# One gather in 64 fetched row by row: by SyncE's and ScalarE's queues in place of GpSimd

## The chip, the cores and the metric

The kernel runs on one core of a Trainium2 chip. The metric is device time in microseconds (us), as a median over executions. The engines of the core are TensorE (PE in the profile, its weight loads PEld), VectorE (DVE), ScalarE (ACT), GpSimd (POOL) and SyncE (SP), each with its own instruction queue (PEq, SPq and so on in the rows). SyncE, ScalarE and GpSimd can issue DMAs.

## The reference

Two graph convolutions over 12500 nodes of 256 features, then a mixture of experts on every node:

```python
def gcn_conv(x, W, b, src, dst, n_nodes):
    ...
    norm = dinv[s] * dinv[d]
    xw = x @ W
    msg = xw[s] * norm[:, None]
    out = jax.ops.segment_sum(msg, d, num_segments=n_nodes)
    return out + b
...
out = relu(batch_norm(gcn_conv(layernorm(x), W1, b1, src, dst, N)))
out = batch_norm(gcn_conv(out, W2, b2, src, dst, N))
x = x + relu(out + layernorm(x))
x = x + ffn(layernorm(x))     # router, top 2 of 6 experts, three linear layers each
```

There are 212500 edges in `src` and `dst`, sorted by `dst`; the self loops that `gcn_conv` adds are handled apart.

## The kernel before

**The aggregation.** Each layer first writes scaled node rows to a table in DRAM (`t_dram[layer]`, 1 KB a row). The edges are cut into chunks of 128 (one a partition), eight chunks make a group of 1024 edges, eight groups a stride; there are 1661 chunks, 208 groups and 26 strides in a layer (the last stride has 61 chunks). For each chunk GpSimd issues one indirect DMA (line 697), which gathers the 128 rows of the edges' sources into one of 32 slots in `spare`; the row numbers stand in `idx_stage`, which ScalarE fills 16 chunks at a time from `srcidx` (line 823). Since `dst` is sorted, a group's targets lie in a window of 128 nodes: VectorE builds one-hot matrices of the targets (line 1221), and TensorE multiplies them with the gathered rows (line 1820) and so sums a group into PSUM. ScalarE keeps two groups' windows (`keep_two`, line 832), TensorE turns them (line 1718), and VectorE adds them to `acc` at the window's start (line 1238).

**The order.** `strides` lays out the loop of all engines: two rounds of four groups (`fours`) make a stride, and behind each stride one block of 448 nodes is multiplied by the weights (`lin`, line 1842), scaled by the root of the degree (line 1274), and given its bias by ScalarE (`add_bias`, line 845). The roots of the block come by a broadcast DMA into `dinv_now`, issued by SyncE in a loop over the strides (line 590) when the block before has been scaled. SyncE has nothing else to do during the gathers.

**What waits for what.** GpSimd waits at a group's first gather until `groups_used` says that the group four before it has been multiplied, and at each 16 chunks for `stage_ready`. TensorE waits for four gathers at a time, on the semaphores `got`. A gather's DMA adds 16 to its semaphore when it has landed.

**Other lines that the rows show.** Line 542 is a DMA of the first stage (x for the late blocks), with a register address on the DRAM side and on the SBUF side, ahead of which stands line 539's DMA. Lines 533 and 534 load the window starts, 533 into one partition. Lines 655 and 657 are the expert tiles: a register load (TENSOR_LOAD), a check of its bounds, and a DMA at that address; lines 488 and 489 are the same for the fill of the regions, issued by SyncE and ScalarE together. Line 1234 is VectorE's register load of a window start. Line 742 is the scatter of the routed rows, by indirect DMA.

Of the kernel before, what the change touches and what calls it, by code (L numbers as in the profile page):

```python
# [17 lines left out]
P = 128  # L18
# [15 lines left out]
STAGE_BUFS = 4  # L34
BIG = float(1 << 20)
# [42 lines left out]
def gnn_moe(nc, N, E, x, src, dst, W1, b1, W2, b2, gamma1, beta1, gamma2, beta2,  # L78
# [44 lines left out]
    assert 0 <= DEAD < QUAD  # L123
# [9 lines left out]
    with ExitStack() as ctx:  # L133
# [86 lines left out]
        dinv_now, dinv_last = spare[:, dinv_at:dinv_at + CH], [spare[:, dinv_at + n * CH:dinv_at + (n + 1) * CH] for n in (1, 2)]  # L220
        lin_tmps = [rbuf[:, u, :, :].rearrange("p b f -> p (b f)")[:, 0:KH * CH].rearrange("p (k n) -> p k n", k=KH) for u in range(2)]
# [105 lines left out]
        def w_of(u, x, m, k, n0, n1):  # L327
# [5 lines left out]
        experts_in = sem("experts_in")  # L333
        edges_in, consts_in, w_row, dn_in, router_in = sem("edges_in"), sem("consts_in"), sem("w_row"), sem("dn_in"), sem("router_in")
# [3 lines left out]
        edges_ready, dst_turned, dst_kept = sem("edges_ready"), sem("dst_turned"), sem("dst_kept")  # L338
        rel_ready, tables_turned, tables_ready, src_kept = sem("rel_ready"), sem("tables_turned"), sem("tables_ready"), sem("src_kept")
        dinv_in, dinv_last_in, dinv_part = sem("dinv_in"), sem("dinv_last_in"), sems("dinv_part", 3)  # L340
        deg_onehot, deg_summed, dinv_ready = sem("deg_onehot"), sem("deg_summed"), sem("dinv_ready")
        base_ready, deg_total, deg_checked, deg_flag, deg_kept, dg_turned = [
            sem(n) for n in ("base_ready", "deg_total", "deg_checked", "deg_flag", "deg_kept", "dg_turned")]
        high_ready = sem("high_ready")
        dn_turned, root_wanted, root_done = sem("dn_turned"), sem("root_wanted"), sem("root_done")
# [35 lines left out]
        NCONST = 2 + 6  # L381
# [4 lines left out]
        DINV_WAITS = [0, 4, 4]  # L386
# [41 lines left out]
        def strides(eng, fours, finish, begin=None):  # L428


            per = STRIDE // RING
            assert per == 2

            def groups(g, at, upto):
                hold(eng)
                for i in range(at, upto):
                    fours(g * per + i, i % 2)

            def both(g, t):
                if begin:  # L440
                    begin(t, g * STRIDE + LEAD)
                finish(t)

            def stride(g, t):
                groups(g, 0, per)
# [7 lines left out]
            groups(CATCH, 0, per // 2)  # L453
            both(CATCH, CATCH - 1)
            groups(CATCH, per // 2, per)
            both(CATCH, CATCH)
            with eng.Fori(CATCH + 1, STRIDES - 1) as g:
                stride(g, g)
            groups(STRIDES - 1, 0, per // 2)
            both(STRIDES - 1, STRIDES - 1)  # L460
            groups(STRIDES - 1, per // 2, per)
# [57 lines left out]
        def _(sp):  # L519
            sp.dma_start(dst_i, dst.rearrange("(t q e) -> q t e", q=P, e=GE)).then_inc(edges_in, 16)  # L520
            sp.dma_start(src_i, src.rearrange("(t q e) -> q t e", q=P, e=GE)).then_inc(edges_in, 16)
            for n, w in enumerate((W1, W2)):
                sp.dma_start(wconv[:, n, :, :], w.rearrange("(k p) n -> p k n", p=P)).then_inc(consts_in, 16)
# [75 lines left out]
            sp.wait_ge(v_turned, NCH)  # L599
            dinv_load(L1)  # L600

            sp.wait_ge(agg_done, 1)
            for n, (t0, t1) in enumerate(DINV_PARTS):
                if t1 == NCH:
                    sp.wait_ge(lin_scaled[L1], NCH)
                sp.dma_start(dinv_all[:, t0 * CH:t1 * CH], dinv_row[:, t0 * CH:t1 * CH].to_broadcast([P, (t1 - t0) * CH])).then_inc(dinv_part[n], 16)
# [6 lines left out]
            dinv_load(L2)  # L613

# [52 lines left out]
        def _(pool):  # L667
# [100 lines left out]
        def _(act):  # L768

            act.wait_ge(dst_turned, 1)  # L770
# [43 lines left out]
            def aggregate(layer):  # L814
# [19 lines left out]
                def fours(i, par):  # L834
# [18 lines left out]
                for n in range(3):  # L853
                    put_indices(n, n)
                with act.If(bad == 0):
# [3 lines left out]
                with act.Else():  # L859
                    with act.Fori(0, NG // (2 * RING)) as i:  # L860
                        for par in range(2):
                            for n in range(PER_ROUND):
                                next_indices(i * 2 + par, par, n)
                    with act.Fori(0, NCH) as t:
# [208 lines left out]
        def _(dve):  # L1073
# [4 lines left out]
            dve.memset(ring[:, 0:], 0.0)  # L1078
# [35 lines left out]
            dve.wait_ge(dst_turned, 1)  # L1114
            for n in range(NT):
                last = dve.tensor_scalar(dst_f[:, n, :], dst_f[:, n, :], wlo[:, n:n + 1], None, ALU.subtract)
            last.then_inc(rel_ready, 1)
# [10 lines left out]
            dve.wait_ge(tables_turned, 1)  # L1128
# [62 lines left out]
            dve.wait_ge(dg_turned, 1)  # L1191
# [20 lines left out]
            def aggregate(run):  # L1212
# [71 lines left out]
                def fours(i, par):  # L1284
# [53 lines left out]
            dve.wait_ge(dn_turned, 1)  # L1338
# [36 lines left out]
            def scale_and_copy(t, q):  # L1375
                for n in (1, 2):
                    if isinstance(t, int) and t + 1 == DINV_WAITS[n]:
                        dve.wait_ge(dinv_part[n], 16)
# [336 lines left out]
        def _(pe):  # L1715
# [14 lines left out]
            turn_table(src_f, NT).then_inc(dst_turned, 1)  # L1730
            pe.wait_ge(rel_ready, 1)
# [55 lines left out]
            last.then_inc(dg_turned, 1)  # L1787
# [5 lines left out]
            def aggregate(run):  # L1793

                def product(j, s):
                    for k in range(KH):
                        last = pe.matmul(ps[:, k, 0:GWIN], slots[:, s, k * P:(k + 1) * P], onehot_gen[:, j, :],
# [3 lines left out]
                def landed(s, use):  # L1801
                    dead_so_far = DEAD * (run + (isinstance(use, int) and use == NG // RING - 1)) if s == SLOTS - QUAD else 0
                    if s % QUAD == 0:
                        pe.wait_ge(got[s // QUAD], 16 * QUAD * (use + run * (NG // RING) + 1) - 16 * dead_so_far)
# [9 lines left out]
                def fast(i, q):  # L1814
# [11 lines left out]
                def general(i, q):  # L1826
                    g = i * RING + q

                    for j in range(CPG):
                        landed(q * CPG + j, i)  # L1830
                    hold(pe)
                    with pe.Fori(0, NW) as k:
# [3 lines left out]
                        for j in range(CPG):  # L1836
                            last = product(j, q * CPG + j)
# [22 lines left out]
                def fours(i, par):  # L1860
                    for q in range(RING):
                        fast(i, q)
# [17 lines left out]
                with pe.Else():  # L1880
                    with pe.Fori(0, NG // RING - 1) as i:
                        for q in range(RING):
                            general(i, q)
                    for q in range(RING):
                        general(NG // RING - 1, q)
# [6 lines left out]
            turn(ps[0:RB, 7, 0:NBLK], dn[:, :]).then_inc(dn_turned, 1)  # L1892
# [203 lines left out]
```

## Time and profile before

| | |
|---|---|
| median of 3 runs | 5367.39 us (5365.68 to 5369.43) |
| the profiled execution's own time | 5368.38 us |
| its span | 5366.6 us |
| granted TensorE clock, mean | 0.812 |
| busy share: PE, DVE, ACT, POOL | 65%, 31%, 17%, 63% |
| DMA moved, mean | 572.97 MB, 107 GB/s |

Times in the profile count from the span's start. The profile's page gives each group of instructions by line, engine, operation and tile, with its busy time, the mean of one, and the idle time ahead of it with what ended most of it. "issue" is idle time in which the engine waited for nothing that the profile shows. The sum of the prediction is made against the profiled execution's own time, 5368.38 us, of which 1.8 us lie around the span.

### The profile page before, as it was taken

The page shows a single profiled execution, that of the slowest core. Times are in us where ns is not written, and L with a number is a line of the kernel's source. Part 1 is how long each engine was busy: PE and PEld are TensorE (multiplying, and loading weights), DVE is VectorE, ACT ScalarE, POOL GpSimd, SP SyncE. Part 2 cuts the span into 40 slices and gives each one's busy share as a digit, 9 for nine tenths or more (in the row PEclk, how much of TensorE's full clock was granted, in tenths as well). Part 3 has the DMA queues.
Part 4 walks back from the last instruction along what each step waited for, and adds up shares of the span by engine and source line. Part 5 has one row for each costly group of instructions (what it writes and reads, how often), then busy time and mean ns, then how long its engine had stood idle before and what let it go on. Part 6 is the DMA issues. An engine that isn't in the chain of part 4 may idle for free.

```text
span 5366.6 us, 54320 instructions
## 1 busy us (share of the span) xinstructions
PE 3490.8 (65%) x14177; PEld 2598.3 (48%) x14178; DVE 1651.2 (31%) x3729; ACT 920.3 (17%) x2020; POOL 3370.9 (63%) x3619
## 2 busy tenths in 40 slices
PE   5565666566566566656566666666666666779998
PEld 4444444444444444444444444444444445568887
DVE  8411111111111111241111111112111127857777
ACT  6200000000000000040000000000000005645556
POOL 0377777777777777737777777777777773521111
PEclk5688787877878878787778788878787787889999
DMA  4633333333333333363333333333333333421111
GB/s 117 212 107 107 108 108 107 108 108 107 108 110 107 108 108 107 108 192 106 108 109 108 107 109 108 107 109 110 107 109 108 106 109 98 148 82 49 51 48 39
DMA packets 264524, 572.97 MB, mean 107 GB/s; under 512 B 67151, under 2 KB 141874, under 8 KB 264178
## 3 DMA queue, kind: packets, MB, share of 16 engines
q0 software_dynamic: 170208, 463.78, 29.8%
q1 hardware_dynamic: 93074, 105.92, 6.8%
q10 hardware_dynamic: 1152, 2.20, 0.1%
q8 instruction: 42, 0.69, 0.1%
q14 instruction: 48, 0.39, 0.0%
HBM read 513.39 MB, written 58.26 MB: 107 GB/s over the span
## 4 chain that ended last, share of the span: by engine, by line
POOL 53%; issue 19%; PE 17%; DMA 5%; DVE 4%; ACT 1%; POOLq 0%; ACTq 0%; DVEq 0%; SPq 0%
POOL spare L697 53%; PE ps L2031 7%; PE ps L2046 4%; PE ps L1820 3%; DMA spare<-messages,idx_stage 3%; PE ps L1746 1%; PE ps L1718 1%; DMA rows_mem<-in_x_dram 1%; DVE spare L1427 1%; DVE spare L1418 0%; ACT acc L881 0%; PE ps L1949 0%; DMA spare<-dinv_row 0%; DVE rows_mem L1457 0%; DVE spare L1422 0%
## 5 line engine op out<-in xcount | busy, mean ns | idle before, releaser
L697 POOL DMA_INDIRECT spare<-messages,idx_stage x3322 | 3141.6, 946 | 1175.7 <-issue 1154.6
L1820 PE MATMUL ps<-spare 128*128 128x256 f32 x6644 | 2264.9, 500 | 1627.4 <-DMA spare<-messages,idx_stage 1526.3
L1820 PEld LDWEIGHTS ps<-spare 128*128 128x128 f32 x6644 | 1569.9, 247 | 2272.9 <-DMA spare<-messages,idx_stage 1234.2
L1221 DVE TENSOR_TENSOR spare<-ps,tables 128x1024 f32<-128x1024 f32 x420 | 512.0, 1220 | 1414.2 <-PE ps L1820 1414.1
L832 ACT ACTIVATE win_rows<-ps 128x512 f32<-128x512 f32 x208 | 124.2, 597 | 3969.9 <-PE ps L1820 3969.9
L1238 DVE TENSOR_TENSOR acc<-acc,ps 128x256 f32 x416 | 175.5, 422 | 1985.9 <-PE ps L1718 1890.5
L758 POOL DMA_INDIRECT out_dram<-acc x112 | 112.1, 1001 | 528.2 <-DVE acc L1668 395.5
L2031 PE MATMUL ps<-acc 128*128 128x256 f32 (+1 forms) x2048 | 416.7, 355 | 5.3 <-issue 4.4
L2031 PEld LDWEIGHTS ps<-acc 128*128 128x128 f32 x2048 | 351.4, 191 | 48.6 <-issue 7.2
L2046 PE MATMUL ps<-acc 128*128 128x256 f32 x896 | 205.5, 380 | 0.9
L1842 PE MATMUL ps<-acc,wconv 128*128 (+1 forms) x448 | 197.1, 586 | 3.1 <-DVE spare L1221 2.8
L2046 PEld LDWEIGHTS ps<-acc 128*128 128x128 f32 x896 | 168.6, 190 | 26.3 <-issue 2.8
L1718 PE MATMUL ps<-ident,win_rows 128*128 128x128 f32 x832 | 150.7, 313 | 0.0
L1718 PEld LDWEIGHTS ps<-ident,win_rows 128*128 128x128 f32 x832 | 129.7, 169 | 36.2 <-issue 14.8
L997 ACT ACTIVATE acc<-acc 128x1029 f32 x128 | 135.7, 1061 | 61.8 <-issue 59.0
L1617 DVE TENSOR_SCALAR acc<-ps,acc 128x256 f32<-128x256 f32 (+1 forms) x256 | 114.9, 449 | 96.0 <-PE ps L2031 64.0
L1023 ACT ACTIVATE acc<-ps,acc 128x256 f32<-128x256 f32 (+1 forms) x256 | 112.8, 441 | 174.6 <-PE ps L2031 152.1
L1842 PEld LDWEIGHTS ps<-acc,wconv 128*128 128x128 f32 x448 | 97.3, 218 | 83.8 <-issue 73.7
L1718 PE MATMUL ps<-ident,acc 128*128 128x128 f32 (+2 forms) x499 | 80.3, 304 | 68.7 <-DVE acc L1372 26.8
L1718 PEld LDWEIGHTS ps<-ident,acc 128*128 128x128 f32 (+2 forms) x499 | 66.3, 153 | 80.2 <-issue 35.8
L1668 DVE SCALAR_TENSOR_TENSOR acc<-ps,acc 128x256 f32<-128x256 f32 x224 | 99.6, 480 | 12.0 <-PE ps L2046 4.8
L1668 DVE SCALAR_TENSOR_TENSOR acc<-acc 128x256 f32<-128x256 f32 x224 | 100.1, 482 | 6.5
(288 smaller groups left out, 2001.1 us busy)
## 6 DMA issues: line engine op xcount, KB each, us to landing
spare<-messages,idx_stage POOLq DMA_INDIRECT x3322, 2.7
rows_mem<-in_x_dram SPq DMA_DIRECT2D x54, 448.0 KB, 4.0
acc<-routed_rows SPq DMA_DIRECT2D x48, 268.0 KB, 3.0
spare<-dinv_row SPq DMA_DIRECT2D x56, 224.0 KB, 3.4
messages<-spare SPq DMA_DIRECT2D x23, 448.0 KB, 5.6
spare<-in_x_dram SPq DMA_DIRECT2D x22, 448.0 KB, 4.4
messages<-ring SPq DMA_DIRECT2D x19, 448.0 KB, 4.5
messages<-rows_mem SPq DMA_DIRECT2D x14, 448.0 KB, 3.8
```

The costliest lines, as they stand in the source:

```text
L697: pool.indirect_dma_start(out=slots[:, c % SLOTS, :], out_offset=None, in_=t_dram[layer], in_offset=bass.IndirectOffsetOnAxis(ap=idx_stage ...
L832: act.activation(win_rows[:, u, :], ps[0:WIN, u, :], ACT.Copy).then_inc(win_kept, 1)
L997: act.activation(we[u][x][:, 0:EA].unsqueeze(1), wx[:, bass.ds(e, 1), 0:EA], ACT.Copy).then_inc(expert_a, 1)
L1221: dve.tensor_tensor(onehot[:, u, :, :], iota_ps.unsqueeze(1).to_broadcast(shape), relT[:, bass.ds(g * CPG, CPG)].unsqueeze(2).to_broadcast ...
L1238: dve.tensor_tensor(sums(w, WIN), sums(w, WIN), turned[:, h, :, :], ALU.add).then_inc(ev_fast, 1)
L1617: dve.tensor_scalar(hT[x][:, 1, 0:rows], ps[:, 2 + 2 * x, 0:rows], bias, 0.0, ALU.add, ALU.max).then_inc(out_sem, 1)
L1668: last = dve.scalar_tensor_tensor(out=yrow[u][:, b, :], in0=terms[b], scalar=wsel[:, u, x, b:b + 1], in1=into[b], op0=ALU.mult, op1=ALU.add)
L1718: return pe.transpose(out, in_, ident[0:n, 0:n])
L1820: last = pe.matmul(ps[0:WIN, q // 2, u * D:(u + 1) * D], onehot[:, u, j, 0:WIN], slots[:, q * CPG + j, :], start=j == 0, stop=j == chunks - 1)
L1842: last = pe.matmul(ps[:, bank + m, 0:CH], wconv[:, run, k, m * P:(m + 1) * P], acc[:, k, bass.ds(t * CH, CH)], start=k == 0, stop=k == KH - 1)
L2031: last = pe.matmul(ps[:, 1 + 2 * x + m, 0:rows], w_of(u, x, layer, k, m * P, (m + 1) * P), rhs[:, k, 0:rows], start=k == 0, stop=k == KH - 1)
L2046: last = pe.matmul(ps[:, 5 + x, b * D:(b + 1) * D], h2T[x][:, k, b * P:(b + 1) * P], w_of(u, x, 2, k, 0, D), start=k == 0, stop=k == KH - 1)
```

## The change: 25 chunks of a layer are fetched row by row

In 25 of the 26 strides of a layer the 64th chunk is not gathered by GpSimd. SyncE fetches 96 of its rows and ScalarE 32, each row by a DMA of its own: 16 row numbers (on ScalarE four) are loaded into registers from one partition of SBUF, and each register gives the address of a DMA that copies 1 KB into one partition of `far`, a buffer for two chunks. A chunk is fetched when the chunk two before it has been used, and a queue first waits until its own rows of the chunk before have landed. TensorE takes the 64th chunk's rows from `far` in place of a slot, after five more waits. The loads of the roots move from SyncE's loop to ScalarE (`load_root`). The row numbers come by two more DMAs at the kernel's start. Some semaphores are merged to make room, and the round and stride numbers are passed separately (`fours(g, par, t)`); the branch for a graph that isn't in order (`Else`) is changed in the same manner and isn't run here. The core of the diff:

```diff
+SP_ROWS, ACT_ROWS = 96, 32
...
+    FARS = STRIDES - 1
+    PER_STRIDE = STRIDE * CPG
+    LAST_QUAD = 2 * QUAD * STRIDES - FARS - DEAD
...
+        far = rows_mem[:, 0:2 * D]
+        far_ids = [mem[P - 1:P, 0:FARS * n].bitcast(I32).rearrange("p (s e) -> p s e", s=FARS)
+                   for mem, n in ((ring, SP_ROWS), (z_mem, ACT_ROWS))]
+
+        def far_rows(eng, layer, k, row, upto):
+
+            ids, at = (far_ids[0], row) if row < SP_ROWS else (far_ids[1], row - SP_ROWS)
+            _, found = nc.values_load_multi_w_load_instructions(
+                ids[:, bass.ds(k, 1), at:at + upto - row].rearrange("p s e -> p (s e)"), engines=[eng.engine], min_val=0, max_val=NPAD - 1,
+                skip_runtime_bounds_check_because="src holds node numbers and the DMA checks its own address")
+            for n, node in enumerate(found):
+                eng.dma_start(far[row + n:row + n + 1, bass.ds(k % 2 * D, D)],
+                              t_dram[layer][bass.ds(node, 1), :]).then_inc(far_in[FAR_SEM[row + n]], 16)
...
+        far_in = sems("far_in", 5)
+        FAR_SEM = [n % 4 for n in range(SP_ROWS)] + [4] * ACT_ROWS
+        FAR_ROWS = [FAR_SEM.count(n) for n in range(5)]
+
+        def far_landed(eng, layer, k, which):
+
+            for n in which:
+                wait(eng, far_in[n], 16 * FAR_ROWS[n] * (k + layer * FARS))
+                hold(eng)
...
         def _(sp):
...
+            far_src = src.rearrange("(s c e) -> s c e", c=PER_STRIDE, e=EC)[0:FARS, PER_STRIDE - 1, :]
+            for n, (a, b) in enumerate(((0, SP_ROWS), (SP_ROWS, EC))):
+                sp.dma_start(far_ids[n], far_src[:, a:b].unsqueeze(0)).then_inc(consts_in, 16)
...
                 load(dinv_now, 0, dinv_in)
-                with sp.Fori(1, STRIDES) as t:
-                    sp.wait_ge(lin_scaled[run], t)
-                    load(dinv_now, t, dinv_in)
+
+            def far_chunks(layer):
+
+                def chunk(k):
+                    if not isinstance(k, int) or k >= 2:
+                        sp.wait_ge(groups_used, (k - 1) * STRIDE + layer * NG)
+                        hold(sp)
+                    far_landed(sp, layer, k, range(4))
+                    hold(sp)
+                    for row in range(0, SP_ROWS, 16):
+                        far_rows(sp, layer, k, row, row + 16)
+
+                chunk(0)
+                chunk(1)
+                with sp.Fori(2, FARS) as k:
+                    chunk(k)
 
             sp.wait_ge(v_turned, NCH)
             dinv_load(L1)
+            sp.wait_ge(consts_in, 16 * NCONST)
+            far_chunks(L1)
...
             dinv_load(L2)
+            for q in range(4):
+                sp.wait_ge(stored[q], 16 * (NCH // 4) * 2)
+            far_chunks(L2)
...
         def _(pool):
...
+                        if c == PER_STRIDE - 1:
+                            break
...
         def _(act):
...
+                def load_root(t):
+                    act.wait_ge(lin_scaled[layer], t)
+                    act.dma_start(dinv_now, dinv_dram.rearrange("(o n) -> o n", o=1)[:, bass.ds(t * CH, CH)].to_broadcast([P, CH])).then_inc(dinv_in, 16)
+
+                def far_part(k, n):
+
+                    if n == 0:
+                        wait(act, groups_used, (k - 1) * STRIDE + layer * NG if not isinstance(k, int) or k >= 2 else 0)
+                        hold(act)
+                        far_landed(act, layer, k, (4,))
+                        hold(act)
+                    share = ACT_ROWS // STRIDE
+                    far_rows(act, layer, k, SP_ROWS + n * share, SP_ROWS + (n + 1) * share)
+
+                def fours(g, par, t):
+                    i = g * 2 + par
                     for q in range(RING):
                         if q % 2 == 0:
                             next_indices(i, par, q // 2)
                         else:
                             keep_two(i * (RING // 2) + q // 2, q // 2)
+                        if q == 1 and t is not None and not (isinstance(t, int) and t == 0):
+                            load_root(t)
+                        if not isinstance(g, int) or g + 1 < FARS:
+                            far_part(g + 1, par * RING + q)
...
         def _(pe):
...
+                def slot(j, q, g, par, odd=None):
+
+                    landed(q * CPG + j, g, par)
+                    if j == CPG - 1 and q == RING - 1 and par == 1:
+                        far_landed(pe, run, g + 1, range(5))
+                        return far[:, bass.ds(g % 2 * D, D)] if odd is None else far[:, odd * D:(odd + 1) * D]
+                    return slots[:, q * CPG + j, :]
...
                     for j in range(chunks):
-                        landed(q * CPG + j, i)
-                        last = pe.matmul(ps[0:WIN, q // 2, u * D:(u + 1) * D], onehot[:, u, j, 0:WIN], slots[:, q * CPG + j, :],
+                        rows = slot(j, q, stride, par)
+                        last = pe.matmul(ps[0:WIN, q // 2, u * D:(u + 1) * D], onehot[:, u, j, 0:WIN], rows,
                                          start=j == 0, stop=j == chunks - 1)
```

## Rows read from the trace of the kernel before

**Rows 1.** Page, the chain that ended last, by engine and by line

```profile
POOL 53%; issue 19%; PE 17%; DMA 5%; DVE 4%; ACT 1%; POOLq 0%; ACTq 0%; DVEq 0%; SPq 0%
POOL spare L697 53%; PE ps L2031 7%; PE ps L2046 4%; PE ps L1820 3%; DMA spare<-messages,idx_stage 3%; PE ps L1746 1%; PE ps L1718 1%; DMA rows_mem<-in_x_dram 1%; DVE spare L1427 1%; DVE spare L1418 0%; ACT acc L881 0%; PE ps L1949 0%; DMA spare<-dinv_row 0%; DVE rows_mem L1457 0%; DVE spare L1422 0%
```

**Rows 2.** Page, the costliest group: count, busy us, mean ns, idle before

```profile
L697 POOL DMA_INDIRECT spare<-messages,idx_stage x3322 | 3141.6, 946 | 1175.7 <-issue 1154.6
```

**Rows 3.** Timeline of GpSimd, each layer's first and last gather: start, us

```profile
213.87 1.30 POOL L697 DMA_INDIRECT spare<-messages,idx_stage  x1 [84.68 <-issue]
...
2289.56 0.95 POOL L697 DMA_INDIRECT spare<-messages,idx_stage  x1 [0.30 <-issue]
2370.16 0.94 POOL L697 DMA_INDIRECT spare<-messages,idx_stage  x1 [79.66 <-issue]
...
4445.54 0.94 POOL L697 DMA_INDIRECT spare<-messages,idx_stage  x1 [0.30 <-issue]
```

**Rows 4.** Busy PE, PEld, DVE, ACT, POOL in a stretch; clock, DMA share, GB/s

```profile
1420.00:1820.00 400.00, 246.75 (x769) 173.10 (x768) 76.22 (x98) 20.52 (x53) 302.51 (x321) 0.80 0.38 108
```

**Rows 5.** Waits of GpSimd at line 697: us in total, times, longest

```profile
POOL spare L697 <- PE ps L1820: 16.1, 53, 0.3
...
POOL spare L697 <- ACT idx_stage L823: 4.9, 16, 0.3
```

**Rows 6.** SyncE's queue, DMA with two register addresses: timeline, then line 542 (ns)

```profile
75.98 0.32 SPq L539 DMA_DIRECT2D rows_mem<-in_x_dram  x1
76.63 0.33 SPq L542 DMA_DIRECT2D spare<-in_x_dram  x1
...
L542 SPq FUSED_REGOPS  x16: 52/66/93, 47.1 to 115.7; - x16
```

**Rows 7.** SyncE's queue, timeline: a 1 KB DMA into one partition, and the next

```profile
29.56 0.30 SPq L533 DMA_DIRECT2D wrow<-window_starts  x1
29.91 0.35 SPq L534 DMA_DIRECT2D acc<-window_starts  x1
```

**Rows 8.** Line 590, a root load's issue: ns minimum/median/maximum, first and last start

```profile
L590 SPq DMA_DIRECT2D spare<-dinv_row x56: 345/346/1544, 212.8 to 4387.3; - x56
```

**Rows 9.** Lines 655 and 657, SyncE's load of a register and its use (ns)

```profile
L655 SPq TENSOR_LOAD <-acc x64: 263/270/284, 4723.5 to 5338.4; - x64
...
L657 SPq FUSED_REGOPS  x64: 37/48/48, 4724.1 to 5338.9; - x64
L657 SPq MOVE acc<-routed_rows x64: 29/29/37, 4724.2 to 5339.0; - x64
```

**Rows 10.** Register loads during the gathers (1234) and beside 268 KB DMAs (488)

```profile
L1234 DVEq TENSOR_LOAD <-wrow x416: 299/305/322, 239.6 to 4454.9; - x139
...
L488 SPq TENSOR_LOAD <-acc x7: 279/672/1107, 4704.8 to 4714.2; - x7
```

**Rows 11.** Line 697, the gathers' landing

```profile
DMA to landing us min/median/max: 2.6/2.7/4.3
```

**Rows 12.** Timeline of ScalarE, VectorE and SyncE's queue around a stride's end

```profile
1498.13 0.60 ACT L832 ACTIVATE win_rows<-ps 128x512 f32<-128x512 f32 x1 [18.89 <-PE ps L1820]
1498.62 1.21 ACT L845 ACTIVATE acc<-rows_mem,vec 128x448 f32 x2
...
1509.80 1.09 DVE L1274 TENSOR_TENSOR rows_mem<-ps,spare 128x896 f32<-128x896 f32 x1
1511.07 0.34 SPq L590 DMA_DIRECT2D spare<-dinv_row  x1
...
1518.15 0.60 ACT L832 ACTIVATE win_rows<-ps 128x512 f32<-128x512 f32 x1 [18.20 <-PE ps L1820]
```

**Rows 13.** Page, DMA queue of SyncE: packets, MB, share of 16 engines

```profile
q1 hardware_dynamic: 93074, 105.92, 6.8%
```

**Rows 14.** GpSimd's scatter under DMA load: timeline, then the stretch's row

```profile
4711.93 0.94 POOL L742 DMA_INDIRECT routed_rows<-tables  x1 [0.30 <-issue]
...
4705.00:4717.00 12.00, 0.80 (x3) 0.21 (x3) 5.95 (x41) 0.00 (x0) 7.53 (x8) 0.50 0.87 292
```

More of the change, by code:

```diff
@@ L432, in strides, with groups @@
             assert per == 2
-            def groups(g, at, upto):
+            def groups(g, at, upto, t=None):
                 hold(eng)
                 for i in range(at, upto):
-                    fours(g * per + i, i % 2)
+                    fours(g, i, t if i == at else None)
             def both(g, t):
@@ L444, in stride @@
             def stride(g, t):
-                groups(g, 0, per)
+                groups(g, 0, per, t)
                 both(g, t)
@@ L452, in strides @@
                 stride(g, g - 1)
-            groups(CATCH, 0, per // 2)
+            groups(CATCH, 0, per // 2, CATCH - 1)
             both(CATCH, CATCH - 1)
-            groups(CATCH, per // 2, per)
+            groups(CATCH, per // 2, per, CATCH)
             both(CATCH, CATCH)
-            with eng.Fori(CATCH + 1, STRIDES - 1) as g:
+            with eng.Fori(CATCH + 1, STRIDES - 2) as g:
                 stride(g, g)
-            groups(STRIDES - 1, 0, per // 2)
+            stride(STRIDES - 2, STRIDES - 2)
+            groups(STRIDES - 1, 0, per // 2, STRIDES - 1)
             both(STRIDES - 1, STRIDES - 1)
@@ L854, in aggregate @@
                     put_indices(n, n)
+                for q in range(4):
+                    act.wait_ge(stored[q], 16 * (NCH // 4) * (layer + 1))
+                for n in range(STRIDE):
+                    far_part(0, n)
                 with act.If(bad == 0):
@@ L859, in aggregate, with indices_of @@
                 with act.Else():
-                    with act.Fori(0, NG // (2 * RING)) as i:
+                    def indices_of(g):
                         for par in range(2):
                             for n in range(PER_ROUND):
-                                next_indices(i * 2 + par, par, n)
-                    with act.Fori(0, NCH) as t:
+                                next_indices(g * 2 + par, par, n)
+                    with act.Fori(0, FARS - 1) as g:
+                        indices_of(g)
+                        for n in range(STRIDE):
+                            far_part(g + 1, n)
+                    for g in range(FARS - 1, STRIDES):
+                        indices_of(g)
+                    add_bias(0)
+                    with act.Fori(1, STRIDES) as t:
+                        load_root(t)
+                        add_bias(t)
+                    for t in range(STRIDES, NCH):
                         add_bias(t)
@@ L1375, in scale_and_copy @@
             def scale_and_copy(t, q):
-                for n in (1, 2):
-                    if isinstance(t, int) and t + 1 == DINV_WAITS[n]:
-                        dve.wait_ge(dinv_part[n], 16)
+                if isinstance(t, int) and t == 3:
+                    dve.wait_ge(dinv_part[1], 32)
                 if not isinstance(t, int) or t + 1 < NCH:
@@ L1793, in aggregate, with product, landed @@
             def aggregate(run):
-                def product(j, s):
+                def product(j, rows):
                     for k in range(KH):
-                        last = pe.matmul(ps[:, k, 0:GWIN], slots[:, s, k * P:(k + 1) * P], onehot_gen[:, j, :],
+                        last = pe.matmul(ps[:, k, 0:GWIN], rows[:, k * P:(k + 1) * P], onehot_gen[:, j, :],
                                          start=j == 0, stop=j == CPG - 1)
                     return last
[L1801 to L1804, printed above, removed]
+                def landed(s, g, par):
+                    if s == SLOTS - QUAD:
+                        if isinstance(g, int) and g * 2 + par == NG // RING - 1:
+                            pe.wait_ge(got[s // QUAD], 16 * LAST_QUAD * (run + 1))
+                        else:
+                            pe.wait_ge(got[s // QUAD], 16 * ((2 * QUAD - 1) * g + (QUAD - 1) * par + QUAD + run * LAST_QUAD))
+                    elif s % QUAD == 0:
+                        pe.wait_ge(got[s // QUAD], 16 * QUAD * (g * 2 + par + run * (NG // RING) + 1))
+                def slot(j, q, g, par, odd=None):
[4 more added lines that the diff above has]
+                    return slots[:, q * CPG + j, :]
                 def turn_two(n, u):
@@ L1824, in fast, with general @@
                         turn_two(i * (RING // 2) + q // 2 - 1, 1 - q // 2)
[L1826 to L1830, printed above, removed]
+                def general(stride, odd, par, q):
+                    g = (stride * 2 + par) * RING + q
+                    final = isinstance(g, int) and g == NG - 1
+                    rows = [slot(j, q, stride, par, odd) if not final or j < CPG - DEAD else slots[:, q * CPG + j, :] for j in range(CPG)]
                     hold(pe)
@@ L1836, in general @@
                         for j in range(CPG):
-                            last = product(j, q * CPG + j)
+                            last = product(j, rows[j])
                         last.then_inc(mm_gen[run], 1)
@@ L1880, in aggregate, with general_pair @@
                 with pe.Else():
[L1881 to L1885, printed above, removed]
+                    def general_pair(h):
+                        for odd in range(2):
+                            for par in range(2):
+                                for q in range(RING):
+                                    general(h * 2 + odd, odd, par, q)
+                    with pe.Fori(0, STRIDES // 2 - 1) as h:
+                        general_pair(h)
+                    general_pair(STRIDES // 2 - 1)
                     pe.wait_ge(agg_done, run + 1)
```

52 lines of the change are left out of this document (26 added, 26 removed).

## The prediction

> **What bounds the kernel now.** The chain of waits is read first [rows 1]: GpSimd's gather, line 697, holds 53% of the span, and the "issue" behind it 19%. The reader should see that these two are one thing. The costliest group says why [rows 2]: 3322 gathers of 946 ns, and the idle time ahead of them is put down to the engine's own issue, not to another engine. Then the timeline of GpSimd gives the pace [rows 3]: in the first layer the first gather starts at 213.87 and the last at 2289.56, 1661 gathers (3322 over two layers), so 2075.69 / 1660 = 1.2504 us each; in the second 2075.38 / 1660 = 1.2502. That is 0.95 us of work and 0.30 of issue every time, through all strides. So a stride of 64 gathers lasts 80.0 us, whatever else is in it. The table of a middle stretch [rows 4] shows the others below it: in 400 us TensorE is busy 247, VectorE 76, ScalarE 20.5. GpSimd's waits [rows 5] name TensorE 53 times and ScalarE 16 times, each no longer than 0.3 us, the usual gap: neither slots nor indices ever came late. Two layers of 2076 us are 77% of the run; the rest is not touched.
>
> **The change, removed part.** One gather in each stride, the 64th, is left out in 25 of 26 strides (the last has none there already). 25 x 1.2503 = 31.3 us a layer, 62.5 us in two. As the issue gap belongs to a gather, nothing is left behind in its place, provided that GpSimd goes on without a wait.
>
> **Added on SyncE.** 96 rows a stride, each a DMA of 1 KB whose address is computed from a register, and six loads of 16 registers. The stride will last 63 x 1.25 = 78.8 us, so SyncE has 0.82 us for a row, all included. Three terms:
> - The address. The nearest row is line 542, the one DMA with a register address on both of its sides, as the new one has [rows 6]: its line before ends at 76.30 and it starts at 76.63, 0.33 us with two register instructions of 52 to 93 ns. Below: no address at all, 0.05 us (from 29.86 to 29.91 in [rows 7]); one register side only, as at line 657, adds an address instruction of 0.048 and a move of 0.029 [rows 9] with their gaps of about 0.04: 0.20.
> - The issue. Line 533 is a DMA of 1 KB into one partition, 0.303 us [rows 7]; a wide one takes 0.346 in the middle of the gathers [rows 8].
> - The load. One register takes 0.27 us [rows 9]. No row shows sixteen in one instruction: from 0.27 (one trip) to 16 x 0.27 = 4.3 us (one trip each). I take four trips, 1.1 us, because the 16 addresses are contiguous bytes of one partition and are fetched in pieces wider than one; that is a choice, the weakest here. That the stage's own traffic doesn't stretch a load is shown by VectorE, which makes 416 of them during the gathers at 299 to 322 ns; it does under the full load of line 488, 0.67 us median [rows 10].
>
> I take 0.33 + 0.30 = 0.63 us a row, 96 x 0.63 = 60.9 us, with loads 6 x 1.1 = 6.5, and 3 us for the five waits and a last landing (the gathers land in 2.7 us [rows 11]): 70.4 us a stride. It is hidden by the 78.8 us of GpSimd's gathers, since a chunk is fetched up to two strides ahead into one of two buffers. Low end: 96 x 0.50 + 1.6 = 50. High end: 96 x 0.68 + 26 + 4 = 95, and then it is not hidden.
>
> **A rule against it.** The Trainium skill's "Runtime: NRT & Kernel Launch", section "Instruction fetch mechanics", says that a register load costs about 200 ns for each register even in bulk. By it six loads would take 19.2 us, the sum would be 83 us instead of 70.4, and SyncE would set the pace; the trace has one register at 270 ns, and no row here shows sixteen.
>
> **Added on ScalarE.** 32 rows a stride in eight parts of four: 32 x 0.63 = 20 us, with eight loads of 0.27 to 1.1 us 22 to 29 us of its queue, beside 4 us of work (20.5 in 400). A part lasts some 3.5 us, and behind it in the queue stand the copies of the windows, the index stages and the biases. The bias is the tightest: now it runs at 1498.62, and VectorE's scaling, which waits for it, at 1509.80 [rows 12]. A part ahead of it moves it to about 1502, 7 us early still. Index stages run three blocks of 20 us ahead, a kept window one group of 10 us. So nothing; without this cover each part would cost its 3.5 us.
>
> **Moved to ScalarE.** The loads of the roots, one a stride, from SyncE (0.346 us) to behind the first kept window, 1518.15, from 1511.07 where SyncE issues one now [rows 12]. The next scaling is one stride later, 70 us on; the load lands in a few us. Nothing. It has to leave SyncE, whose queue now stands in the fetches: behind 70 us of rows it would come too late.
>
> **TensorE** gets five waits and five no-ops before the 64th chunk and a register address: a dozen small instructions, at the 0.05 us of one [rows 6] about 0.6 us a stride. It is idle 153 of 400 us [rows 4], 30 us a stride. Nothing. The two loads of addresses are issued ahead of the weights, which nobody needs before SyncE's next long wait is over; the merged semaphores change no order.
>
> **Contention.** 128 rows a stride are 0.13 MB beside 8.3 MB. If each were cut into 16 pieces, 2048 packets at 63 ns (6.8% x 16 x 5366.6 us / 93074, [rows 13]) are 129 us of 16 x 78.8: 10% more DMA load over 38%. GpSimd's pace doesn't notice load: in the scatter at line 742 it is the same 0.94 and 0.30 us with the DMA engines at 0.87 [rows 14]. A landing 1 us later meets a ring of four groups, 30 us of gathers.
>
> **Sum.** 5368.38 us, the profiled execution's time, less 62.5 = 5305.9. The median shown is 1 us below that execution, so 5305 us. Its own range, from a few us of waits at strides and the run's spread, is 5299 to 5312.
>
> **Rivals.**
> - SyncE sets the pace (the other side). Chunks come one in P us; a layer lasts 25 P and some 46 us for its last stride (61 x 1.25 less the 30 us that the ring lets GpSimd run ahead). Against 2076 us the point of no gain is P = 81; below 78.8 the gain is whole. At the high end of 95 a layer is 2421, and the time 5367 + 2 x 345 = 6057 us. For it: a trip for each register makes 60.9 + 26 + 3 = 90 by itself, a layer of 2296 and 5807 us, and nothing shown excludes it. Against it: the addresses lie in one contiguous piece, and with the address at its low end even sixteen trips fit (48 + 26 + 3 = 77).
>   By the skill's rule above (83 us a stride) the time would be 25 x 83 + 46 = 2121 a layer, 5458 us.
> - GpSimd's gather gets dearer, through contention with 3200 more DMAs a layer. The gain is gone at 31.3 / 1636 = 19 ns a gather: 5367 us; at half of it 5336. For it: the DMA load rises. Against it: the pace under load [rows 14].
> - ScalarE's queue comes too late, with the index stages or the windows, so that a stride gets a wait in place of the gather: 1.25 us a stride would be no change at all, 5367. Against it: the spare 7, 10 and 60 us above.
>
> **How the numbers follow.** Forecast 0.80; SyncE's pace 0.13 (0.07 of it for a trip per register, 0.06 for a row that is dearer than both of its rows or a pace just over 78.8); dearer gathers 0.05; ScalarE 0.02. The range goes past the forecast's own to take in half a dearer gather: 5297 to 5337, which leaves out most of SyncE's case. Faster by over 0.2% (10.7 us, about what a measurement of this kernel can tell from no change): 0.80 and most of the dearer gathers, 0.84. Same: 0.04. Slower: 0.12.
>
> **What would show it.** Right: line 697 has 3272 gathers at the same 1.25 us; a layer takes 2044.5 us from its first to its last; SyncE's rows stand some 0.6 us apart and it then waits for groups used; TensorE never waits for a fetched row. Wrong: GpSimd idle before a stride's first gathers with TensorE as releaser, TensorE waiting for a row, and SyncE's queue without a pause; its load of 16 registers near 4 us would be the cause. A gather above 950 ns would show contention.

## The result and the profile after

The changed kernel takes 5314.09 us (median; 5311.30 to 5314.69) where the kernel before takes 5366.53 beside it: 0.990, interval 0.9888 to 0.9912. That is 52 us of the 62.5 that 50 gathers cost, and 9 us more than the 5305 forecast: inside the range of 5297 to 5337, outside the likeliest case's own 5299 to 5312. The profiled execution took 5311.3 us, with a span of 5309.6; against the profiled execution before, and so against the sum's 5305.9, that is 57 us less and 5.4 too many.

The gathers of both layers in the trace of the changed kernel (line 748, which was 697), layer by layer, and the stretch of [rows 4]; columns as there:

```profile
L748 POOL DMA_INDIRECT spare<-messages,idx_stage x1636: 942/946/1297, 215.9 to 2269.2; - x182
L748 POOL DMA_INDIRECT spare<-messages,idx_stage x1636: 942/946/959, 2348.3 to 4392.1; - x182
...
1420.00:1820.00 400.00, 234.99 (x763) 165.78 (x762) 72.72 (x94) 22.95 (x52) 302.50 (x321) 0.80 0.40 111
```

The gather is what it was [rows 2, 4]: 0.946 us, and GpSimd busy 302.50 of 400 us; the DMA share rose from 0.38 to 0.40. So nothing got dearer. Layer 2 takes 2043.8 us from first to last gather, 31.6 less than in [rows 3] and as forecast (2044.5). Layer 1 takes 2053.3, only 22.3 less. So 9 us of the gain are missing in layer 1, and none in layer 2. Outside the two layers this execution is 3 us shorter than the one before; why, is open, and it is the reason that its whole time misses the sum by 5.4 us only. GpSimd's and TensorE's waits, and GpSimd's timeline at the end of layer 1, say where:

```profile
POOL spare L748 <- PE ps L1918: 32.0, 74, 4.4
...
PE ps L1918 <- DMA rows_mem<-messages: 157.3, 9, 28.9
...
2059.30 0.94 POOL L748 DMA_INDIRECT spare<-messages,idx_stage  x1 [2.28 <-PE ps L1918]
...
2141.36 0.94 POOL L748 DMA_INDIRECT spare<-messages,idx_stage  x1 [3.61 <-PE ps L1918]
...
2224.20 0.94 POOL L748 DMA_INDIRECT spare<-messages,idx_stage  x1 [4.43 <-PE ps L1918]
```

The longest wait for TensorE was 0.3 us before [rows 5] and is 4.4 now. Three waits, 10.3 us in all, stand 82 to 83 us apart at the last strides of layer 1. TensorE in turn waits for a fetched row nine times, up to 28.9 us; most of that is covered, because GpSimd runs a ring of four groups ahead, and only what exceeds it reaches GpSimd. So fetched rows were late, and late by more from stride to stride. That they were SyncE's and not ScalarE's is shown below, where a change to SyncE's alone ends the waits. The rows of both, at the start of layer 1, in the middle of it, and the loads (ns minimum/median/maximum; first and last start; "..." stands for lines left out):

```profile
L236 SPq DMA_DIRECT2D rows_mem<-messages x82: 237/238/334, 217.7 to 259.6; - x82
...
L236 SPq FUSED_REGOPS  x1921: 64/64/122, 402.3 to 2059.5; - x193
L236 SPq DMA_DIRECT2D rows_mem<-messages x1921: 528/529/1084, 402.5 to 2059.7; - x193
L236 ACTq DMA_DIRECT2D rows_mem<-messages x664: 238/552/714, 400.0 to 2060.0; - x166
...
L232 ACTq TENSOR_LOAD <-z_mem x166: 316/321/723, 400.8 to 2058.7; - x166
...
L232 SPq TENSOR_LOAD <-ring x121: 1020/1027/1047, 401.2 to 2058.4; - x121
```

The issue of one row takes 0.238 us in the first two chunks, which are written out with a fixed half of the buffer, and 0.529 in the loop, where the half is an address in a register too. The load of 16 registers takes 1.03 us. The turn of SyncE's loop gives its pace, in layer 1 and then in layer 2 (20 branches from 480.8 to 2055.3, so 1574.5 / 19 = 82.9 us a stride; 23 from 2528.6 to 4292.4, so 80.2):

```profile
L640 SPq COMPARE_BRANCH  x20: 54/56/58, 480.8 to 2055.3; - x20
...
L640 SPq COMPARE_BRANCH  x23: 44/54/54, 2528.6 to 4292.4; - x23
```

Both are more than GpSimd's 63 x 1.25 = 78.8. On the page, the chain that ended last, which was GpSimd's by 53% [rows 1], now runs through SyncE's queue for 31%; TensorE's products with fetched rows and the queues [rows 13] stand there as follows:

```profile
SPq 31%; POOL 27%; issue 18%; PE 16%; DVE 4%; DMA 3%; ACT 1%; ACTq 0%; POOLq 0%; DVEq 0%
SPq L236 27%; POOL spare L748 27%; PE ps L2133 7%; PE ps L2148 4%; SPq L232 3%; PE ps L1918 2%; DMA spare<-messages,idx_stage 1%; PE ps L1831 1%; PE ps L1803 1%; DMA rows_mem<-in_x_dram 1%; ACT acc L966 1%; DVE spare L1512 0%; DVE spare L15
...
L1918 PE MATMUL ps<-rows_mem,spare 128*128 (+1 forms) x100 | 39.5, 485 | 157.3 <-DMA rows_mem<-messages 157.3
...
q1 hardware_dynamic: 228014, 99.66, 7.6%
q10 hardware_dynamic: 49952, 15.39, 1.3%
q14 instruction: 187, 1.53, 0.1%
```

Theory A, from these rows: SyncE became the pace of a stride, and a lead hides it. The first two chunks take 50 us each instead of 83, so SyncE starts some 60 us ahead; a layer fetched at P us a stride takes 100 + 23 P + 46. In layer 1 that is 100 + 23 x 82.9 + 46 = 2053, what it took; in layer 2 100 + 23 x 80.2 + 46 = 1991, less than GpSimd's 2044, so nothing is seen of it. The threshold is P = (2044 - 146) / 23 = 82.5. The rivals: the missing time is the price of something else that was moved or added (B), or of the rows' traffic (C).

### The profile page after: what moved, and what is told of

The parts are those of the page before. It is cut to its first block, busy times and chain, and to the rows that moved or that the text cites. A ratio compares the mean times of both kernels' runs of the same rounds, so it can differ in the third digit from the quotient of the medians.

```text
span 5309.6 us, 75503 instructions
## 1 busy us (share of the span) xinstructions
PE 3420.5 (64%) x14177; PEld 2564.0 (48%) x14178; DVE 1649.9 (31%) x3729; ACT 942.1 (18%) x2020; POOL 3323.2 (63%) x3569
## 3 DMA queue, kind: packets, MB, share of 16 engines
q1 hardware_dynamic: 228014, 99.66, 7.6%
## 4 chain that ended last, share of the span: by engine, by line
SPq 31%; POOL 27%; issue 18%; PE 16%; DVE 4%; DMA 3%; ACT 1%; ACTq 0%; POOLq 0%; DVEq 0%
SPq L236 27%; POOL spare L748 27%; PE ps L2133 7%; PE ps L2148 4%; SPq L232 3%; PE ps L1918 2%; DMA spare<-messages,idx_stage 1%; PE ps L1831 1%; PE ps L1803 1%; DMA rows_mem<-in_x_dram 1%; ACT acc L966 1%; DVE spare L1512 0%; DVE spare L1503 0%; PE ps L2051 0%; PE ps L1940 0%
## 5 line engine op out<-in xcount | busy, mean ns | idle before, releaser
L748 POOL DMA_INDIRECT spare<-messages,idx_stage x3272 | 3093.5, 945 | 1169.3 <-issue 1136.4
L1918 PE MATMUL ps<-spare 128*128 128x256 f32 x6544 | 2169.4, 491 | 1484.6 <-DMA spare<-messages,idx_stage 1396.0
L1918 PEld LDWEIGHTS ps<-spare 128*128 128x128 f32 x6544 | 1518.6, 243 | 2091.4 <-DMA spare<-messages,idx_stage 1063.0
L1918 PE MATMUL ps<-rows_mem,spare 128*128 (+1 forms) x100 | 39.5, 485 | 157.3 <-DMA rows_mem<-messages 157.3
L874 ACT ACTIVATE idx_stage<-tables 128x16 int32 (+1 forms) x214 | 44.9, 211 | 497.8 <-issue 469.6
L1803 PE MATMUL ps<-ident,acc 128*128 128x128 f32 (+2 forms) x499 | 77.2, 295 | 69.8 <-DVE acc L1458 28.4
```

The source lines that it names most:

```text
L748: pool.indirect_dma_start(out=slots[:, c % SLOTS, :], out_offset=None, in_=t_dram[layer], in_offset=bass.IndirectOffsetOnAxis(ap=idx_stage ...
L1803: return pe.transpose(out, in_, ident[0:n, 0:n])
```

## The experiments

The chips of the two rounds of runs were not the one above, so each ratio is to the kernel before on the same chip. The whole gain would be 1 - 62.5 / 5366.5 = 0.988. The 9 us in question are 0.0017 of the time, and an interval is about 0.0033 wide: so the times alone don't decide between the theories, and the traces do, except for the change and its moved code, whose times lie clearly apart on one chip. The microseconds expected in the first four runs were for the chip above; on theirs the kernel before takes 12 us more.

**The removal alone.** The 64th chunk is neither gathered nor fetched, so its rows are missing from the sums; the loads of the roots stay on ScalarE.

```diff
-            far_chunks(L1)
...
-            far_chunks(L2)
...
-                            far_part(g + 1, par * RING + q)
...
-                        return far[:, bass.ds(g % 2 * D, D)] if odd is None else far[:, odd * D:(odd + 1) * D]
```

> The removal alone: the 64th chunk is neither gathered nor fetched, and the dinv loads stay on ScalarE (the rows of the 64th chunk are left out of the sums). Theory A (SyncE is the pace of a stride, 82.8 us in layer 1 against GpSimd's 78.8, and GpSimd's three waits of 10.3 us in all come from rows that land late): both layers take 2043 to 2044 us from first to last gather, no wait of GpSimd on TensorE, 5304 us (5302 to 5306). Rival B (the missing 9 us are the price of something the change moves and that is still here, the dinv loads on ScalarE or fewer waits between TensorE and GpSimd): layer 1 stays near 2053 us and the time at 5311 to 5315.

Measured: 5314.14 us, before 5378.42, ratio 0.9882 (0.9866 to 0.9899). Layer 1's gathers and GpSimd's waits:

```profile
L744 POOL DMA_INDIRECT spare<-messages,idx_stage x1636: 942/946/1297, 216.6 to 2260.5; - x182
...
POOL spare L744 <- PE ps L1905: 20.4, 67, 0.3
```

Layer 1 now takes 2043.9 us, and no wait is over 0.3. As it stands 5314 lies in rival B's range; against the kernel before on its own chip, though, this one gains 64 us, the whole. Rival B falls by the trace: the loads of the roots are still on ScalarE here.

**A fixed half.** SyncE's loop is written out for two strides a turn.

```diff
-                eng.dma_start(far[row + n:row + n + 1, bass.ds(k % 2 * D, D)],
+                to = bass.ds(k % 2 * D, D) if half is None else slice(half * D, (half + 1) * D)
+                eng.dma_start(far[row + n:row + n + 1, to],
...
-                with sp.Fori(2, FARS) as k:
-                    chunk(k)
+                with sp.Fori(1, FARS // 2) as h:
+                    for half in range(2):
+                        chunk(h * 2 + half, half)
```

> SyncE's loop takes two strides a turn, so that the half of the buffer that a row goes to is a fixed address and only the row's address is in a register; all 96 rows are fetched as before. Theory A: a row is then one piece of 1 KB issued in 0.24 us, a chunk takes 49 to 51 us instead of 79 to 80, SyncE waits for TensorE in each stride, GpSimd never waits, 5304 us (5302 to 5306). Rival C (it is the rows' traffic itself, 96 small copies beside GpSimd's descriptors, that costs GpSimd time): as many rows are moved, so the time stays at 5311 to 5315. Rival B: 5311 to 5315.

Measured: 5312.91 us, ratio 0.9878 (0.9861 to 0.9894). SyncE's rows and its waits, GpSimd's wait, layer 1's gathers, and SyncE's queue:

```profile
L237 SPq DMA_DIRECT2D rows_mem<-messages x2018: 237/237/373, 400.1 to 2059.9; - x184
...
SPq L61 <- PE ps L1921: 1174.7, 44, 30.6
...
POOL spare L751 <- PE ps L1921: 21.7, 71, 0.3
...
L751 POOL DMA_INDIRECT spare<-messages,idx_stage x1636: 942/949/1298, 215.2 to 2264.4; - x182
...
q1 hardware_dynamic: 95534, 99.40, 6.4%
```

The issue is 0.237 us throughout, SyncE waits for TensorE some 27 us a stride (1174.7 / 44), and GpSimd never waits. As many rows are fetched and layer 1 takes as long as layer 2 (2049 us each), so rival C falls as the cause of the 9 us in layer 1. One thing stays open: with rows fetched a gather takes 948 ns in the runs on this chip, and 945 in the run without them, 5 us a layer; on the other chips it takes 945 to 946 with rows fetched. Whether the rows or the single execution make these 3 ns is not shown. The queue's packets show what the half in a register did: 228014 - 95534 = 132480 fewer, 30 for each of the 23 x 96 x 2 = 4416 rows of the loop. With a fixed half a row is one packet of 1 KB and one of 4 bytes; in the loop of the changed kernel it is 16 packets of 64 bytes (the trace has 70656, 16 x 4416) and 16 of 4 bytes. The Trainium skill's "DMA: Bandwidth & Descriptors", section "Why a DMA increments its semaphore by 16 and not by 1", says that a contiguous one-row copy can be split in software into a multiple of 16 so that it runs on all engines; the 16 packets agree with the split; on which engines they ran is not shown.

**Sixteen pieces, fixed half.** As the run before, but one element in 16 of each fetched row is left out, so that the copy is 16 pieces of 60 bytes that can't be joined to one run.

```diff
+                if half is not None:
+                    out, from_ = [m.rearrange("o (a b) -> o a b", a=16)[:, :, 0:15] for m in (out, from_)]
```

> As the run before with fixed halves, but of each row 15 elements in every 16 are fetched, so that the copy is 16 pieces of 60 bytes that can't be joined (one feature in 16 of the 64th chunk is left out). Theory A1 (the price of 0.53 us is the cutting into 16 pieces): issue 0.50 to 0.55 us, a chunk 76 to 80 us, GpSimd's waits of some 10 us may come back in layer 1, 5306 to 5315. Rival A2 (the price is the second address in a register): issue 0.24 us, a chunk 50 us, no waits, 5304 us.

Measured: 5313.64 us, ratio 0.9881 (0.9865 to 0.9898).

```profile
L240 SPq FUSED_REGOPS  x2013: 37/37/43, 400.4 to 2059.0; - x183
L240 SPq DMA_DIRECT2D rows_mem<-messages x2014: 527/527/1302, 399.8 to 2059.4; - x184
...
POOL spare L753 <- PE ps L1923: 20.1, 66, 0.3
...
L643 SPq COMPARE_BRANCH  x10: 54/54/54, 528.2 to 1952.1; - x10
...
q1 hardware_dynamic: 239534, 99.38, 7.8%
```

The issue is back at 0.527 us: the 16 pieces are the price, as A1 said, and the second register costs only the longer address instruction (64 ns against 37). The waits did not come back, which A1 had allowed for: a turn of two strides takes 1423.9 / 9 = 158.2 us, so a stride 79.1, and with all 25 chunks at that pace 25 x 79.1 + 46 = 2024 us is still less than a layer of gathers. So the pieces alone do not cost the 9 us.

**The code moved, with empty instructions.**

```diff
+            for _ in range(81):
+                hold(sp)
             sp.wait_ge(w_ready, 1)
...
             far_chunks(L1)
+            for _ in range(175):
+                hold(sp)
```

> The change as it is, with 81 empty instructions on SyncE ahead of layer 1's loop and 175 behind it, so that layer 1's loop lies elsewhere in the code and all behind it keeps its place modulo 256. Theory A3 (a turn of layer 1's loop costs 2.5 to 3.1 us where layer 2's costs 0.2 because of where its code lies): a stride of SyncE falls from 82.8 to about 80.0 us in layer 1, its lead of 60 us or so lasts to the end, GpSimd's 10.3 us of waits go, 5304 us (5302 to 5307). Rival D (layer 1 is slower for what runs beside it, not for its code): still 82 to 83 us a stride and 5311 to 5315.

Measured: 5318.05 us, ratio 0.9889 (0.9872 to 0.9905), SyncE still at 82.8 us a stride in layer 1. The instruction count of the profile is that of the changed kernel, 75503: the empty instructions left no code, so this was the change once more and tells nothing of A3. As a second run of it, it is of use:

```profile
POOL spare L752 <- PE ps L1922: 23.3, 67, 3.2
...
L752 POOL DMA_INDIRECT spare<-messages,idx_stage x3272 | 3103.2, 948 | 1164.1 <-issue 1140.1 <-PE ps L1922 23.3 <-ACT idx_stage L878 0.6
```

The gather was 3 ns slower in this execution (948 against 945), so a layer of gathers lasts 2049 us and the threshold rises to 82.7: the three waits of 10.3 us have shrunk to one of 3.2. A few tenths of a microsecond in P decide.

**The change again, and its code moved by real instructions.** Two runs on one chip; the second has 64 waits, long met, ahead of layer 1's loop and behind it:

```diff
+            for _ in range(64):
+                sp.wait_ge(edges_in, 32)
+                hold(sp)
             sp.wait_ge(w_ready, 1)
```

> The change itself once more, timed on the chip of the three runs beside it, as the measure for them (the empty instructions of e4_shifted_code left no trace, so that run was the change again too: 5318 us where before took 5378). Theory A: 0.989 to 0.990 of before, SyncE at 82.8 and 80.2 us a stride.

> The change with 64 waits that are long met on SyncE ahead of layer 1's loop and 64 behind it, which, unlike the empty instructions of the run before, are real instructions: layer 1's loop moves by 64 places, layer 2's by 128. In layer 1 SyncE stops for 0.35 us after every 128 instructions and for 2.4 to 3.1 us at each turn, in layer 2 for 0.22 at each turn. Theory A3 (this is where the loop's 309 instructions lie against blocks of 128: in layer 1 they touch four blocks, in layer 2 three): layer 1's stride falls from 82.8 to 80.0 to 80.4 us, its stops at the turn to 0.2, GpSimd's waits for late rows go, 3 to 9 us less than the change beside it. Rival D (layer 1 is slower for what runs beside it): 82 to 83 us a stride and the time of the change.

Measured: the change 5318.88 us (5316.98 to 5318.99), ratio 0.9903 (0.9888 to 0.9918), at 82.8 and 80.2 us a stride; moved 5304.82 us (5301.56 to 5306.83), ratio 0.9878 (0.9862 to 0.9893). GpSimd's and TensorE's waits and the queue that brings instructions, for the change:

```profile
POOL spare L748 <- PE ps L1918: 31.1, 64, 4.7
...
PE ps L1918 <- DMA rows_mem<-messages: 170.7, 10, 29.1
...
q14 instruction: 187, 1.53, 0.1%
```

and for the moved code, with the turns of layer 1's loop (1523.0 / 19 = 80.2 us a stride):

```profile
POOL spare L754 <- PE ps L1924: 19.2, 63, 0.3
...
q14 instruction: 78, 0.64, 0.0%
...
L643 SPq COMPARE_BRANCH  x20: 45/50/54, 479.1 to 2002.1; - x20
```

A3 holds: the same instructions, 64 places on, take 80.2 us a stride instead of 82.9, TensorE no longer waits for any fetched row, and layer 1 takes 2044.3 us instead of 2055.6. Layer 1 accounts for 11.3 of the 14.8 us between the two profiled executions; 2.2 lie between the layers, and their cause is open. The medians differ by 14.1 us, more than the 3 to 9 expected. What a turn costs in layer 1 of the changed kernel is seen in its chain of waits (start, us):

```profile
1061.83 0.04 issue
1061.88 0.05 SPq L640
1061.93 3.07 issue
1065.00 0.05 SPq L640
```

Behind the branch SyncE stands for 3.07 us (2.4 to 3.1 over layer 1's turns), and in the recorded sequence for another 0.35 us or so after every 128 instructions, three times a turn. In layer 2, and in the moved layer 1, it is 0.22 to 0.24 behind the branch and the stops of 0.35 are gone. The loop has 309 recorded instructions a turn, and the instruction queue brought 187 packets against 78. In the changed kernel 118 of its packets fall in layer 1's loop (400 to 2220 us) and 11 in layer 2's (2450 to 4290 us): the code was fetched anew at each turn, or not, by where the loop began. The Trainium skill's "Runtime: NRT & Kernel Launch", section "Instruction fetch mechanics", says that a taken branch whose target is outside the fetched window makes the engine wait for a fetch; the trace agrees, with 2.4 to 3.1 us for it.

**All rows on SyncE.** 128 rows in place of 96, none on ScalarE.

```diff
-SP_ROWS, ACT_ROWS = 96, 32
+SP_ROWS, ACT_ROWS = 128, 0
```

> The change with all 128 rows on SyncE's queue and none on ScalarE's. Theory A (a stride of the layer takes the longer of SyncE's and GpSimd's): SyncE 128 x 0.74 + 8 x 1.03 + 3 = 106 us a stride in layer 1, 104.6 in layer 2, the first two strides being faster; some 23 strides by 25 to 27 us more in each layer, less the lead: 6400 us (6300 to 6500). Rival (rows in flight, not issuing, set SyncE's pace): less than 100 us a stride.

Measured: 6617.45 us, one run. SyncE's turns in layers 1 and 2, and the waits:

```profile
L640 SPq COMPARE_BRANCH  x23: 48/54/58, 457.7 to 2843.2; - x23
...
L640 SPq COMPARE_BRANCH  x23: 48/54/58, 3215.2 to 5645.2; - x23
...
POOL spare L748 <- PE ps L1912: 1335.5, 94, 32.9
...
PE ps L1912 <- DMA rows_mem<-messages: 2398.4, 46, 57.3
```

A stride takes 108.4 us and 110.5 us, where 106 and 104.6 were expected: with 409 recorded instructions a turn the loop is now fetched anew in both layers (2.4 to 3.3 us behind the branch). The rival, rows in flight that set SyncE's pace, would have been under 100 us and falls. With these paces the theory's sum fits: 132 + 23 x 108.4 + 46 = 2671 and 132 + 23 x 110.5 + 46 = 2720, against 2675.6 (215.9 to 2891.5) and 2719.0 (2974.4 to 5693.4) measured. The time lies outside the expected 6300 to 6500; the dearer turns are 23 x (2.4 + 5.9) = 191 of the 217 us by which it is over 6400.

**One chunk in 32.** Every round has a fetched chunk, each in a fixed half, 64 rows by SyncE and 64 by ScalarE; three semaphores of earlier stages are used again.

```diff
-                        if c == PER_STRIDE - 1:
+                        if c % SLOTS == SLOTS - 1:
...
-                    if j == CPG - 1 and q == RING - 1 and par == 1:
-                        far_landed(pe, run, g + 1, range(5))
+                    if j == CPG - 1 and q == RING - 1:
+                        far_landed(pe, run, g * 2 + par + 1, range(2))
+                        return far[:, par * D:(par + 1) * D]
```

> What the trace points to: one chunk in every 32 is fetched by address instead of one in 64, 64 of its rows by SyncE and 64 by ScalarE, and every row goes to a fixed half of the buffer. 51 gathers of a layer fall away instead of 25. Theory A (GpSimd's gathers set the pace as long as each queue takes less than a round's 31 x 1.25 = 38.8 us): SyncE 64 x 0.41 + 4 x 1.03 + 3 = 33 us a round, ScalarE 31 us of issuing and some 4 of its own work, so 2 x 51 x 1.25 = 127.5 us less than before: 0.976 of it, some 62 us under the change. Rival E (ScalarE becomes the pace, because its 35 us are spread around waits for TensorE): 40 to 42 us a round, 104 rounds, 4160 to 4370 us for both layers where before has 4151: as slow as before or slower.

Measured: 5240.37 us (5238.36 to 5245.66), ratio 0.9759 (0.9745 to 0.9772): 131 us less than before (127.5 were expected) and 79 less than the change on the same chip.

```profile
L756 POOL DMA_INDIRECT spare<-messages,idx_stage x3220 | 3044.6, 946 | 1149.0 <-issue 1130.1
...
POOL spare L756 <- PE ps L1926: 18.9, 62, 0.3
...
SPq L61 <- PE ps L1926: 420.2, 86, 8.1
...
L236 SPq DMA_DIRECT2D rows_mem<-messages x2760: 224/225/477, 400.1 to 2059.6; - x198
L236 ACTq DMA_DIRECT2D rows_mem<-messages x2747: 228/235/554, 400.7 to 2059.8; - x197
```

Twice as many rows and the gather is still 946 ns. SyncE takes 32 us from a chunk's first load to its last row, in rounds of 38.8, and waits for TensorE. Rival E falls: no engine took GpSimd's place as the pace. How much more the two queues could carry was not tried.

## Why the prediction was right, and where it was not

- **Removed part.** Right: 3272 gathers at the same pace, 31.6 us less in layer 2. Layer 1 gave 22.3, for the reasons below.
- **The issue of a row.** The mis-sized term, and the largest part of what made SyncE slower than forecast; not by itself the cause of the 9 us, as the sixteen pieces with a fixed half and the moved code have it too and lose nothing. The prediction took 0.30 us from a DMA of 1 KB into one partition [rows 7]; it measured 0.53 in the loop. It had seen that a row might be cut into 16 pieces, but counted that only as packets on the DMA engines, not as time of the queue that issues them. With one piece it is 0.24.
- **The address.** 0.33 was taken from line 542 [rows 6]. A row came every 0.74 us, so it was 0.74 - 0.53 = 0.21, the low end. The row was 0.74 instead of 0.63, 96 of them 71 us instead of 60.9.
- **The load.** Called the weakest choice, and right in size: 1.03 us for 16 registers against 1.1, 0.32 for four. That it makes four trips was a guess that no run shows. The Trainium skill's rule of about 200 ns a register (the page and section quoted ahead) would make it 3.2 us; the trace does not agree, with 64 ns a register.
- **The rest of a stride.** 3 us were allowed. From 71 + 6 x 1.03 = 77.2 to the measured 80.2 it is 3.0 in layer 2. That is the size forecast, but by chance: some 1.6 us of it are the waits and the branch, the rest lies around the loads. In layer 1 it is 5.7, because its code is fetched anew at each turn, which the prediction had not thought of, and this is what brought layer 1 over the threshold: without it (the moved code, and layer 2) no gather waits longer than the usual 0.3 us.
- **SyncE hidden.** 70.4 us a stride were forecast under 78.8; it took 82.9 and 80.2, and SyncE never waited for groups used. So SyncE's rival, in its form of a dearer row and a pace just over 78.8, came true as a mechanism: in both layers SyncE was slower than the gathers, and in layer 1 it held them up, though not by the load that was named first. It cost little because the rival's own formula was too severe: 25 P + 46 counts all chunks at P and puts the threshold of the whole gain at (2044 - 46) / 25 = 79.9; the prediction said 78.8. Two chunks go out at 50 us, so it is 100 + 23 P + 46 and the threshold 82.5. By the prediction's formula layer 1 at 82.9 would have taken 2119 us and lost 43; it took 2053. The two errors had opposite signs, so that the time fell inside the range is in part luck: the lead of the two fast chunks was not foreseen.
- **TensorE never waits for a fetched row.** Wrong: nine times, 157 us, of which the ring hid all but 10.3.
- **ScalarE, the moved loads, contention.** Right: the loads' place costs nothing (the removal alone has it too), and on the chip of the result the gather stays at 945 to 946 ns with 135000 more packets on SyncE's queue. On the chip of the first experiments 3 ns stay open, as said there.

## What to carry to other kernels

When work moves to a queue that runs beside the bound, cost the queue's own time for each instruction in the very form it will have: one run or many pieces, fixed or register addresses, written out or in a loop. Compare its pace with the bound's over the whole stage, not for one turn: a lead at the start can hide a slower queue until it runs out, and then the waits appear only in the last turns. Where the time is near that threshold, a few tenths of a microsecond a turn decide it.

## What the runs showed of the hardware

- A row copy of 1 KB took 0.24 us to issue as one run and 0.53 us as 16 pieces; as pieces it made no difference whether the SBUF address was fixed or in a register.
- One load of 16 registers took 1.03 us, of four 0.32 us, during the gathers.
- The same loop of 309 instructions took 2.4 to 3.1 us behind its branch, with stops of 0.35 us after every 128 instructions, or 0.22 us and none, by where it began; 64 places moved it from the one to the other. With 409 it paid in both layers.
- The gather's mean differed by 3 ns between executions (945 to 948), which is 10 us of this kernel's time; the cause is open.
